# A vision tower on one core: each lane's skewed load of the position scores as four transfers of 32 rows

**Trace summary.** The page is one execution under the profiler, slowest core; times in us unless marked ns, Lnnn a source line. Parts: engine busy times, 40 slices in busy tenths (PEclk is TensorE's granted clock), DMA queues, the critical chain, the costliest instruction groups (busy, mean ns, idle before and its releaser), DMA issues.

```text
span 225.5 us, 6657 instructions
## 1 busy us (share of the span) xinstructions
PE 198.5 (88%) x2784; PEld 170.0 (75%) x2784; DVE 132.4 (59%) x302; ACT 101.2 (45%) x221; POOL 93.2 (41%) x189
## 2 busy tenths in 40 slices
PE   1999999404888999989999999979999999999994
PEld 1998779404766977867988797868778878898894
DVE  2385130433486377988469778774686776368501
ACT  7112401008704646157668537434773634556221
POOL 3044000008999998402999720189002007800400
PEclk9999999955599999999999999999999999999999
DMA  6891239995102682003220000224100000100101
GB/s 229 281 260 63 86 126 225 244 247 202 68 1 92 196 214 105 29 3 159 103 88 0 3 3 3 97 80 149 60 3 3 0 3 1 38 3 0 37 1 35
DMA packets 8031, 19.95 MB, mean 88 GB/s; under 512 B 1169, under 2 KB 3106, under 8 KB 8002
## 3 DMA queue, kind: packets, MB, share of 16 engines
q1 hardware_dynamic: 7314, 19.16, 27.2%
q10 hardware_dynamic: 688, 0.38, 0.7%
HBM read 14.81 MB, written 4.72 MB: 87 GB/s over the span
## 4 chain that ended last, share of the span: by engine, by line
PE 63%; DMA 11%; DVE 9%; POOL 8%; issue 4%; ACT 2%; SPq 1%; DVEq 0%; POOLq 0%
PE ps L1596 9%; PE ps L1614 9%; DMA wo<-w_o_dram 8%; PE ps L1418 5%; PE ps L1530 5%; PE ps L1402 4%; PE ps L1369 3%; PE ps L1499 3%; PE ps L1627 3%; PE ps L1543 3%; PE ps L1383 3%; PE ps L1468 2%; PE ps L1388 2%; DVE top L1039 2%; PE ps L1623 2%
## 5 line engine op out<-in xcount | busy, mean ns | idle before, releaser
L424 POOL TENSOR_TENSOR var_eps<-mv,norm_eps 128x1 f32<-128x1 f32 x34 | 7.4, 218 | 60.3 <-DVE mv L980 60.3
L777 ACT ACTIVATE hid<-ps,col 128x196 f32<-128x196 f32 x48 | 17.7, 422 | 24.3 <-PE ps L1596 24.1
L1596 PE MATMUL ps<-n2T,w 96*128 96x196 f32 (+2 forms) x120 | 25.4, 341 | 0.0
L1369 PE MATMUL ps<-ident,prob 113*128 113x113 f32 x96 | 13.6, 284 | 12.7 <-ACT prob L672 12.5
L1623 PE MATMUL ps<-wtok 128*128 128x128 f32 x168 | 24.8, 287 | 0.0
L1092 DVE RECIPROCAL inv<-ps 96x196 f32<-96x196 f32 x16 | 22.0, 1372 | 3.4 <-PE ps L1388 3.4
L1623 PEld LDWEIGHTS ps<-wtok 128*128 128x128 f32 x168 | 22.1, 198 | 1.9 <-issue 1.4
L1369 PEld LDWEIGHTS ps<-ident,prob 113*128 113x128 f32 x96 | 10.5, 151 | 15.4 <-ACT prob L672 13.6
L1596 PEld LDWEIGHTS ps<-n2T,w 96*128 96x128 f32 (+2 forms) x120 | 19.2, 186 | 2.5 <-issue 1.1
L425 POOL TENSOR_TENSOR rstd<-var_eps,minus_half 128x1 f32<-128x1 f32 x34 | 19.8, 583 | 2.7
L1614 PE MATMUL ps<-w_kept,hid 128*113 128x64 f32 (+2 forms) x144 | 20.7, 288 | 0.0
(11 more groups left out here) (135 smaller groups left out, 412.3 us busy)
## 6 DMA issues: line engine op xcount, KB each, us to landing
raw_scores<-raw SPq DMA_DIRECT2D x8, 480.0 KB, 3.1
posS<-raw_scores SPq DMA_DIRECT2D x8, 464.5 KB
xt<-x_dram SPq DMA_DIRECT2D x8, 384.0 KB, 9.8
xT<-x_t_dram SPq DMA_DIRECT2D x6, 384.0 KB, 12.3
w<-w_fc_dram SPq DMA_DIRECT2D x2, 576.0 KB, 15.9
xT_first<-x_t_dram SPq DMA_DIRECT2D x2, 384.0 KB, 5.9
out_dram<-res SPq DMA_DIRECT2D x8, 96.0 KB, 1.8
wtok<-w_tok_dram SPq DMA_DIRECT2D x1, 576.0 KB, 3.6
```

Of the source, the lines that this page charges most:

```text
L777: last = act.activation(blocks(hid_all[:, j, i, :]), ps[w][:, bank, i * BOTH:(i + 1) * BOTH].rearrange("p (x t) -> p x t", t=TOK), ACT.Gel ...
L1369: last = pe.transpose(ps[w][:, m // 3, (m % 3) * P:(m % 3) * P + ROWS], prob[w][0:ROWS, m, :, :].rearrange("p r t -> p (r t)"), ident[0:RO ...
L1596: last = pe.matmul(dst, w1[a:b, kc, cols], blocks(n2T_all[a:b, kc, :]), start=(opened and k == 0 and not (small and i > 0)), stop=(k == le ...
```

**Starting point.**

| | us |
|---|---|
| median of three runs | 225.72 (225.71 to 226.52) |
| profiled execution, its own time | 227.54 |
| span of the profiled execution | 225.5 |
| TensorE busy | 198.5 (88%) |
| VectorE busy | 132.4 (59%) |
| ScalarE busy | 101.2 (45%) |
| GpSimd busy | 93.2 (41%) |
| mean granted clock of TensorE | 0.962 |

**Computes.**

```python
def rel_shift_gather(pos_attn, context_len, shift):
    b, n, s, m = pos_attn.shape
    pos_attn = pos_attn.reshape(b, n, m, s)[:, :, shift:, :]
    pos_attn = pos_attn.reshape(b, n, s, m - shift)[..., :context_len]
    return pos_attn
...
    content_score = jnp.einsum('bind,bjnd->bnij', q + r_w_bias * SCALE, k)
    r_head = jnp.einsum('td,dnh->tnh', position_embeds, r_kernel)
    pos_score = jnp.einsum('bind,tnd->bnit', q + r_r_bias * SCALE, r_head)
    pos_score = rel_shift_gather(pos_score, s, shift=1)
    attn_prob = jax.nn.softmax(content_score + pos_score, axis=-1)
```

**Change tried.** One load per lane and step becomes four, each of 32 rows with its own start in the scratch and its own rows of `posS`. Each transfer adds 16 to the semaphore, so that the two waits on it count 64 for each step instead of 16.

```diff
+TILES = P // TILE
...
             def store_scores(m, w):
                 if m > 0:
-                    sp.wait_ge(pos_loaded[w], 16 * m)
+                    sp.wait_ge(pos_loaded[w], 16 * TILES * m)
...
                 sp.wait_ge(raw_stored[w], 16 * m + 16)
-                skewed = bass.AP(scratch[w].tensor, TILE - 1, [[TILE * RAW, P // TILE], [RAW - 1, TILE], [1, SHIFTED]])
-                sp.dma_start(posS[w][:, 0:SHIFTED], skewed).then_inc(pos_loaded[w], 16)
+                for t in range(TILES):
+                    skewed = bass.AP(scratch[w].tensor, t * TILE * RAW + TILE - 1, [[RAW - 1, TILE], [1, SHIFTED]])
+                    sp.dma_start(posS[w][t * TILE:(t + 1) * TILE, 0:SHIFTED], skewed).then_inc(pos_loaded[w], 16)
...
                 if a == 0:
-                    dve.wait_ge(pos_loaded[w], 16 * n + 16)
+                    dve.wait_ge(pos_loaded[w], 16 * TILES * (n + 1))
```

**After the run.** Run time went down by 4.5%.

| | before | after |
|---|---|---|
| median of four runs, us | 226.12 | 216.22 (214.64 to 217.79) |
| ratio to before, 95% interval | | 0.9552 (0.9468 to 0.9637) |
| profiled execution, its own time / span, us | 227.54 / 225.5 | 216.7 / 214.9 |
| TensorE busy, us | 198.5 (88%) | 197.2 (92%) |
| idle time of TensorE ahead of the first probabilities, us | 12.08 | 2.40 |

The change makes the kernel 4.5% faster. A ratio compares only executions that were not in the chip's slower state, so it can differ a little from the quotient of two medians. The engines do the same work; what went is the stop near 42 us. These are SyncE's issues and then VectorE's first two additions in order of time, of the kernel after (start, us, work; in brackets the idle time ahead and what ended it). They answer to the earlier trace rows.

A forecast was written before the change was run, and what follows sets the result against it. The prediction took the first two score loads on four engines, with wo and xt behind them, to bound the start of the probabilities; moving that from 53.3 to near 44 us gave 225.7 - 9.5 = 216.2 us, range 211.5 to 221.5.

The forecast's parts named there:

- each load goes to four engines: Score loads before the change: outer dimension four puts each on four of sixteen engines, at 74 to 92 GB/s.
- wo and xt end right behind the second load: First step: each of the four engines is backed up by two loads, so wo lands at 50.5 us, xt at 51.3.
- The pair was to take 4 us instead of 17: First two score loads, 929 KB at about 235 GB/s on sixteen engines, were to end near 36 us.
- Six more issues: Ahead of wo: at most 0.53 us each, some 2 to 3 us together, mostly hidden while the queues drain.
- the later loads give nothing: Score loads after the first two: awaited for nothing measurable, so splitting them was to gain nothing.
- The sum: Whole kernel: probabilities start near 44 us instead of 53.3, POOL's chain moves along, 225.7 - 9.5 = 216.2 us.
- TensorE's gap: TensorE's standstill of 12.08 us until 54.05 us, restarting at half clock; most of it was to close.
- full clock behind the shorter gap: TensorE after its restart: a higher clock may give a little more gain; no size was given.
- the rival: Transfers of 32 rows still go to few engines, nothing lands sooner, kernel takes 228 us; chance of slower 0.05.
- the added issues delay: SyncE's extra issues ahead of wo and xt were to delay both by 3 us if transfers still used few engines.

**Why the prediction was right.**

The main cause of the measured 4.5% is the number of DMA engines that carry the first pair of score loads: four before, because the outer dimension of the source pattern counted four groups, and sixteen after, because each transfer has 32 rows outermost. With one unsplit transfer of the same bytes whose pattern had 16 groups outermost the kernel took 215.68 us, with 8 groups 220.65 us, with the 4 of before 226.2 us, and the share of the DMA engines that a load alone in the queue kept busy went from about 0.8 to 0.5 to 0.25. (The patterns of 16 and 8 groups place the scores wrongly and serve only to read the time.) The Trainium skill, page "DMA: Bandwidth & Descriptors", section "Why a DMA increments its semaphore by 16 and not by 1", says that the largest number up to 16 that divides the slowest dimension of both patterns is how many engines are used; the three shares agree.

The kernel got shorter by way of wo, the weights that GpSimd waits for, which are loaded behind the pair. wo landed at 40.0 instead of 50.5 us, and GpSimd's next chain began at 40.1 instead of 50.6 us. From there to TensorE's first transposition of the normalised tokens of step 1 it took 21.2 us before and 21.1 us after, and from there to the end 153.7 us in both. The 10.5 us of wo are thus the 10.6 us between the two spans. xt, the patches that ScalarE waits for, is close behind wo: with the one transfer over 8 groups, and with only the first pair split, the chain of waits ran through lane 1's xt instead.

Point by point:

- That each load goes to four engines, since its outer dimension is four, was right, by the shares above. Four transfers of 32 rows written as 4 groups of 8 kept the share at 0.26 (100 GB/s), so several transfers with an outer count of four do not use more engines than one. The same section states that such a transfer takes the lowest-numbered engines; that the four transfers shared their engines agrees with it, though the share does not show which ones they are.
- That wo and xt end right behind the second load, because they stand on the backed-up engines, was right. In the kernel after wo landed at 40.0 instead of 50.5 us and lane 1's xt at 42.9 instead of 52.2, though both were issued 1.6 to 1.7 us later. The score loads' own landing counts too, as soon as wo and xt are early: with wo, xt and the row vectors issued ahead of unchanged loads, xt was never awaited, the scores landed at 47.0 and 54.5 us, and the kernel took 229.36 us, 1.5% slower. In the kernel before, VectorE's 15.5 us of waiting for the scores did not lie on the chain that ended last.
- The pair was to take 4 us instead of 17, to end near 36 us, the loads behind to follow by 42 us, and the probabilities to start near 44 us. The landings were right: the last of the eight transfers was issued at 33.3 us, and each landed 2.3 to 3.3 us after its issue, so the pair was there by 36.6 us at the latest; xt landed at 41.3 and 42.9, and the probabilities began at 43.94 us. The durations were taken too small on both sides: from the first issue to the second lane's scores the pair took 19.2 us before (29.82 to 48.97), and 5.5 to 6.5 us after.
- Six more issues were to cost 2 to 3 us ahead of wo, mostly hidden, at 0.53 us at most for each. 0.53 us is the median of such issues in the kernel before and 0.64 us the longest; the eight issues took 3.57 us where the two took 1.65, wo was issued 1.7 us later, and in the total they cost nothing measurable: the single transfer with 16 groups, which lacks them, took 215.68 against 216.22 us, with intervals that lie over each other (0.949 to 0.961 and 0.947 to 0.964). The Trainium skill, same page, section "Rules for kernel authors", advises one large transfer over two on halves of the partitions, as these share the engines anyway; the two times agree that the splitting by itself gives nothing. Here it is the way to write the true skew with 32 rows outermost.
- That the later loads give nothing was right. With only the first pair split the kernel took 216.37 us.
- The sum, 225.7 - 9.5 = 216.2 us, met the 216.22 us. So close a hit is in part luck: the medians differ by 9.9 us and the profiled spans by 10.6, and the executions of the kernel after spread from 214.64 to 217.79 us. The 9.5 us were also read from TensorE's gap, which closed by 9.4 us (54.05 to 44.68) but does not lie on the chain that ended last; that chain is GpSimd's from wo on, which the prediction had move along with it.
- That full clock behind the shorter gap may give a little more is not borne out. TensorE's granted clock was 0.54 between 54 and 62 us before and fell in the kernel after too, to 0.50 between 45 and 47 us and 0.67 between 47 and 49, and GpSimd's chain over this stage took the same 21.2 us. It took 21.2 us again in the one transfer with 16 groups, where the clock stayed at 1.00.

One step failed, the price of the rival. If the transfers still went to few engines, nothing was to land sooner and the added issues were to delay wo and xt by 3 us, for 228 us. Built as such, with four groups in each of the four transfers, it took 223.06 us, 1.1% faster than before, and wo landed at 45.1 instead of 50.5 us. What failed is "the added issues delay": while only the pair is under way, four engines move 97 to 104 GB/s; once the loads behind are issued, all sixteen are busy, and the second load gets about 59 GB/s (an estimate: its 464.5 KB, 475.6 thousand bytes, in the 8.06 us between the two waits' ends at 40.91 and 48.97 us). Later issues of what comes behind leave the slow engines to the pair. With a wait that held those issues until lane 0's scores had landed, and the loads as before, the kernel took 223.23 us: the same gain without any splitting. It too brought both forward, the scores to 35.7 and 42.6 us and xt to 46.0 us; about 2 us of that came from an earlier landing of the store in that execution.

**What to carry to other kernels.**

Read the DMA share of a transfer where it is alone in the queue: a share well under one with GB/s to match means that its pattern reaches only some of the engines, and the outer count of the pattern is the first thing to look at. Such a transfer is slow itself and delays every full-width transfer behind it, so its price stands in the landing of others (here wo and xt, with 18 us from issue to landing). Follow the chain that ended last to see which of them matters: here it was GpSimd's wait for wo, and neither TensorE's gap nor VectorE's wait for the scores. Putting the others ahead of the slow transfers only moved the delay here (229.36 us). If the pattern can't be written with a larger outer count, split it along the inner rows; if it can't be split either, try to issue what follows somewhat later.

**What the runs showed of the hardware that was not expected.**

- A wait added in front of the loads behind the pair made the kernel 1.3% faster (0.9866, 0.9808 to 0.9923), because xt, issued 3.4 us later, landed 5.3 us sooner.
- Each of the four engines moves some 25 GB/s when only they work (100 GB/s over four), and some 12 to 16 GB/s when all sixteen are busy (200 to 250 GB/s for most of 35 to 45 us of the kernel before). Later in the same queue up to 416 GB/s were reached, between 49 and 51 us of the kernel after; why the rate differs so much was not tried.
- From its issue until the first score load could be issued, the store of the scores took 2.6 us in some profiled executions (28.78 - 26.22), 4.1 us in others (30.13 - 26.04), and 4.9 us with only the first pair split (30.62 - 25.68), with the same code ahead of it. That is up to 2.3 us on the path that starts all this, and of the size of the spread of the runs of one kernel (214.64 to 217.79).
